# Perceiver block on one core: the context statistics of the second cross-attention move into the loop of the first

## What was changed

The separate loads and the VectorE work on them are removed from both later stages. In the first loop VectorE takes bn_stats of the next batch's rows at tiles 9, 10 and 12 (5, 4 and 4 of them), bn_aggr of the current batch's at tile 2 and stores the variance at tile 4. The first batch's bn_stats stand ahead of the loop. The load that refills a buffer waits for its bn_stats too. The power on GpSimd is made in the wide heads for all 16 batches, two for each pair and four in the last turn but one.

```diff
+    STATS_AT = {9: (0, 5), 10: (5, 9), 12: (9, KT)}
...
                 def reload_nat(b, j):
                     sp.wait_ge(nat_high, 2 * j - 2)
                     sp.wait_ge(nat_low, 2 * j - 2)
+                    sp.wait_ge(ctx_summed, 2 * j - 2)
                     load_nat(b, j)
...
+            def sum_context(dve, b, j, lo, hi):
+                if lo == 0:
+                    dve.wait_ge(nat_loaded[b], 16 * (j - b) + 32)
+                    if not (isinstance(j, int) and j == 0):
+                        dve.wait_ge(ctx_measured, 2 * j)
+                    dve.sem_inc(m.turns_dve, 1)
+                for k in range(lo, hi):
+                    ins = nc.vector.bn_stats(ctx6[:, k, :], m.ctx_nat[:, b, k, 0:DC])
+                if hi == KT:
+                    ins.then_inc(ctx_summed, 2)
+
+            def measure_context(dve, j):
+                dve.wait_ge(ctx_summed, 2 * j + 2)
+                dve.sem_inc(m.turns_dve, 1)
+                for k in range(KT):
+                    ins = nc.vector.bn_aggr(ctx_mv[:, k, :], ctx6[:, k, :])
+                ins.then_inc(ctx_measured, 1)
+
+            def keep_variance(dve, j):
+                dve.wait_ge(ctx_measured, 2 * j + 1)
+                out = m.ctx_ve[:].rearrange("p (b k) -> p b k", k=KT)[:, bass.ds(j, 1), :].rearrange("p o k -> p (o k)")
+                nc.vector.tensor_scalar(out, ctx_mv[:, :, 1], 1e-5, None, ALU.add).then_inc(ctx_measured, 1)
+
             def dve_batch(dve, t, b, first_pair, follow):
                 j, first = 2 * t + b, first_pair and b == 0
                 for k in range(KT):
+                    if k == 2:
+                        measure_context(dve, j)
+                    if k == 4:
+                        keep_variance(dve, j)
+                    if follow and k in STATS_AT:
+                        sum_context(dve, 1 - b, j + 1, *STATS_AT[k])
                     if k % 2 == 0:
...
                 split_T_high(dve, 1, 1)
+                sum_context(dve, 0, 0, 0, KT)
                 by_pair(dve, dve_batch)
...
 def wide_heads_stage(nc, m, dram):
...
-                for i in range(WIDE_STATS):
-                    context.load(sp, i)
...
-                    for i in range(WIDE_STATS):
-                        if (3 * i + 2) // 4 + 1 == t or (t == PAIRS - 1 and (3 * i + 2) // 4 + 1 > t):
-                            context.rstd(pool, i)
+                    if t + 1 < PAIRS:
+                        for j in range(2 * t, 2 * t + 2 if t + 2 < PAIRS else BATCHES):
+                            context.make(pool, j)
...
-                    measure(4 * t)
                     if t + 1 < PAIRS:
                         rope(t + 1, 0)
-                    measure(4 * t + 1)
                     if t + 1 < PAIRS:
                         rope(t + 1, 1)
                     for b in range(2):
                         sm.less_max(dve, b, 2 * t + b, 4 + b)
-                    measure(4 * t + 2)
                     sm.sum(dve, 0, 2 * t)
-                    measure(4 * t + 3)
                     sm.sum(dve, 1, 2 * t + 1)
...
 def experts_stage(...):
-                    if e % 4 == 2 and 2 <= e // 4 < n_stats:
-                        context.load(sp, e // 4)
...
-                    for k in range(3 * max(0, e - 3) // 4, 3 * max(0, e - 2) // 4):
-                        if k < 3 * n_stats:
-                            context.part(dve, k)
```

More of the change, by code:

```diff
@@ L218, in l0_stage @@
     ones_set = m.sem("l0_constants_set")
+    ctx_summed, ctx_measured = m.tally("ctx_summed").sem, m.tally("ctx_measured").sem
+    STATS_AT = {9: (0, 5), 10: (5, 9), 12: (9, KT)}
     ctxT_high, ctxT_low = m.sem("l0_ctxT_high_ready"), m.sem("l0_ctxT_low_ready")
@@ L243, in l0_stage @@
         recip = sb("recip", [P, H])
+        ctx6, ctx_mv = sb("ctx6", [P, KT, 6]), sb("ctx_mv", [P, KT, 2])
         on = m.mq0[0:DC + 1]
@@ L727, in _ @@
                 split_T_high(dve, 1, 1)
+                sum_context(dve, 0, 0, 0, KT)
                 by_pair(dve, dve_batch)
+                dve.wait_ge(ctx_measured, 2 * BATCHES)
                 for g in range(len(GROUPS)):
@@ L739, in l0_stage @@
         m.tally("ctx_loaded_" + n).close(32 * PAIRS)
+    for n in ("ctx_summed", "ctx_measured"):
+        m.tally(n).close(2 * BATCHES)
 HP = 8
@@ L1373, in set_rows @@
         pool.wait_ge(self.rows_set, 3)
[L1376 to L1433, removed]
-        self.nc.gpsimd.tensor_tensor(m.ctx_rstd[:, cols], m.ctx_ve[:, cols], m.nhalf[:, 0:KT], ALU.pow
[L1435 to L1444, removed]
@@ L1447, in wide_heads_stage, with __init__, make @@
+class ContextRstd:
+    def __init__(self, nc, m):
+        self.nc, self.m, self.done = nc, m, m.tally("rstd_of_rows_ready")
+    def make(self, pool, j):
+        m, cols = self.m, slice(j * KT, (j + 1) * KT)
+        self.nc.gpsimd.tensor_tensor(m.ctx_rstd[:, cols], m.ctx_ve[:, cols], m.nhalf[:, 0:KT], ALU.pow
+                                     ).then_inc(self.done.sem, 1)
 def wide_heads_stage(nc, m, dram):
@@ L1466, in wide_heads_stage @@
         oT = sb("oT", [P, HP, P])
-        context = ContextStats(nc, m, sb, dram, 0, WIDE_STATS)
+        context = ContextRstd(nc, m)
         w = m.wq_c, m.wk_c
@@ L1473, in wide_heads_stage @@
         with nc.Block() as block:
-            @block.sync
-            def _(sp):
-                for i in range(WIDE_STATS):
-                    context.load(sp, i)
             @block.tensor
@@ L1646, in divide @@
                                                 ALU.mult).then_inc(sm.probs_ready.sem, 1)
-                context.set_pads(pool)
                 for n in range(2):
@@ L1655, in _ @@
                     divide(t)
-                    for i in range(WIDE_STATS):
-                        if (3 * i + 2) // 4 + 1 == t or (t == PAIRS - 1 and (3 * i + 2) // 4 + 1 > t):
-                            context.rstd(pool, i)
+                    if t + 1 < PAIRS:
+                        for j in range(2 * t, 2 * t + 2 if t + 2 < PAIRS else BATCHES):
+                            context.make(pool, j)
+                context.done.wait(pool, BATCHES)
             @block.vector
@@ L1676, in attn_out @@
                     nc.vector.tensor_tensor(m.AO[:, t, :], ps[:, 6, 0:D], m.Y[:, t, :], ALU.add).then_inc(ao_ready, 1)
-                def measure(k):
-                    if k < 3 * WIDE_STATS:
-                        context.part(dve, k)
                 nc.vector.tensor_copy(oT[:], m.bv_c[:].unsqueeze(2).broadcast_to([P, HP, P])
@@ L1707, in wide_heads_stage @@
     sm.close()
-    context.close()
+    context.done.close(BATCHES)
 LAT = S
@@ L2352, in experts_stage @@
         gT = sb("gT", [E + 1, ROWS])
-        n_stats = BATCHES - WIDE_STATS if dram is not None else 0
-        if n_stats:
-            context = ContextStats(nc, m, sb, dram, WIDE_STATS, n_stats)
         probs, work = a[:, :, 0:E], w_[:, :, 0:E]
@@ L2365, in _ @@
                     fl.load(sp, i, i)
-                for i in range(min(2, n_stats)):
-                    context.load(sp, i)
                 for e in range(unroll, n_experts):
@@ L2449, in _ @@
                     fl.split(pool, e % unroll, e // unroll)
[L2450 to L2453, removed]
             @block.scalar
```

## The computation

```python
def _L0_xattn_ref(x, context, Wq, Wk, Wv, Wo, bo):      # 8 heads of 64
    q = (x @ Wq).reshape(B, Nq, HEADS, DIM_HEAD)
    k = (context @ Wk)...; v = (context @ Wv)...
    attn = softmax(einsum('bihd,bjhd->bhij', q, k) * SCALE)
    return einsum('bhij,bjhd->bihd', attn, v)... @ Wo + bo

def _L1_xattn_ref(x, latents, mask, ...):                # x is the context
    xn = layernorm(x, ln_x_g, ln_x_b)                    # mean and variance of each context row
    ln = layernorm(latents, ln_l_g, ln_l_b)
    ...

x = x + _L0_xattn_ref(_layernorm(x), ctx_768, ...)
x = x + _L0_attn_ref(_layernorm(x), ...)
x = x + _L0_ffn_ref(_layernorm(x), ...)                  # 16 heads of 64, then 31 experts of which 3 are gated
x = x + _L1_xattn_ref(ctx_768, _layernorm(x), ...)
x = x + _L1_attn_ref(_layernorm(x), ...)
x = x + _L1_ffn_ref(_layernorm(x), ...)
```

## Where the time went without the edit

| | |
|---|---|
| median of three runs | 1172.64 us (1168.25 to 1173.28) |
| profiled execution, its own time | 1166.11 us |
| its span | 1164.3 us |
| busy: TensorE, VectorE, ScalarE, GpSimd | 1077.6, 786.9, 567.4, 599.9 us |
| mean granted clock of TensorE | 0.968 |
| loop of the first cross-attention | from about 32 to 408 us of the span |
| wide heads | from about 488 to 616 us |

### Profiler output for the unedited kernel

One profiled execution on the slowest core, in us unless ns is written; L12 is line 12 of the kernel. 1 busy time (PEld: TensorE's weight loads), 2 busy tenths in 40 slices (PEclk: granted clock), 3 DMA queues, 4 the chain that ended last, 5 costly groups with the idle time before them and its releaser, 6 DMA issues. The chain is left out here.

```text
span 1164.3 us, 20648 instructions
## 1 busy us (share of the span) xinstructions
PE 1077.6 (93%) x7103; PEld 848.8 (73%) x7103; DVE 786.9 (68%) x1910; ACT 567.4 (49%) x988; POOL 599.9 (52%) x507
## 2 busy tenths in 40 slices
PE   6999999999999989899977999889999968989998
PEld 4667777777777757556655998668989855759897
DVE  5466777777867868599955799778888865831112
ACT  3577776777677734344442333353434323533431
POOL 5375776677757646256761243485656514420110
PEclk9899999999999989999997999899999989989999
DMA  6134132113111000112102233433535200021110
GB/s 139 43 101 128 43 78 48 42 42 84 42 42 43 1 0 1 43 44 65 44 2 62 62 84 88 108 87 86 126 90 129 65 1 1 1 55 37 37 37 18
DMA packets 115857, 65.56 MB, mean 56 GB/s; under 512 B 91356, under 2 KB 110920, under 8 KB 115784
## 3 DMA queue, kind: packets, MB, share of 16 engines
q1 hardware_dynamic: 115784, 64.62, 23.0%
HBM read 63.86 MB, written 0.52 MB: 55 GB/s over the span
## 5 line engine op out<-in xcount | busy, mean ns | idle before, releaser
L562 POOL TENSOR_TENSOR l_probs_low<-l_probs,l_probs_high 128x512 fp32r<-128x512 f32 x96 | 128.6, 1340 | 132.3 <-ACT l_probs L519 132.2
L518 ACT ACTIVATE l_probs_high<-ps 128x512 fp32r<-128x512 f32 (+1 forms) x208 | 124.7, 600 | 85.6 <-PE ps L400 84.2
L2534 DVE SCALAR_TENSOR_TENSOR X<-ps,gates,X 128x128 f32<-128x128 f32 x328 | 88.4, 342 | 114.3 <-PE ps L2405 114.1
L634 DVE TENSOR_REDUCE l_mx<-ps 128x1 fp32r<-128x1602 f32 x64 | 116.8, 1825 | 67.7 <-PE ps L377 67.7
L2462 ACT ACTIVATE e_hid<-ps,e_b 128x1024 f32<-128x1024 f32 x68 | 75.9, 1116 | 124.9 <-PE ps L2395 124.9
L662 DVE TENSOR_TENSOR l_probs_low<-l_probs,l_probs_high 128x512 fp32r<-128x512 f32 (+1 forms) x112 | 118.8, 1065 | 17.6 <-ACT l_probs L519 17.3
L2405 PEld LDWEIGHTS ps<-e_w,e_hid 128*128 128x128 f32 x1088 | 125.4, 192 | 5.3 <-ACT e_hid L2462 1.9
L2405 PE MATMUL ps<-e_w,e_hid 128*128 128x128 f32 x1088 | 127.1, 276 | 0.9 <-issue 0.9
L519 ACT ACTIVATE l_probs<-ps 128x512 f32<-128x512 f32 (+1 forms) x208 | 123.8, 595 | 0.0
L1853 POOL TENSOR_TENSOR l_krec<-l_n,nhalf 128x26 f32<-128x26 f32 x16 | 71.6, 4476 | 65.2 <-DVE l_n L2161 65.1
L398 PE MATMUL ps<-l_u_high,l_ctxT_high 97*128 97x512 f32 (+1 forms) x208 | 90.2, 434 | 1.3 <-issue 0.8
(11 more groups left out here) (376 smaller groups left out, 2446.2 us busy)
## 6 DMA issues: line engine op xcount, KB each, us to landing
l_ctxT<-in_ctxT SPq DMA_DIRECT2D x32, 600.4 KB, 4.8
ctx_nat<-in_ctx SPq DMA_DIRECT2D x16, 576.0 KB
l_ctx<-in_ctx SPq DMA_DIRECT2D x16, 576.0 KB
wide_context<-in_ctx SPq DMA_DIRECT2D x9, 576.0 KB
e_w<-in_w SPq DMA_DIRECT2D x18, 256.0 KB, 3.1
e_w<-in_w SPq DMA_DIRECT2D x64, 64.0 KB, 1.9
e_context<-in_ctx SPq DMA_DIRECT2D x7, 576.0 KB
X<-in_x SPq DMA_DIRECT2D x1, 512.0 KB, 3.8
```

Source lines behind the costliest of these rows:

```text
L518: nc.scalar.activation(ph[0:r, s, :], score, ACT.Exp).then_inc(probs_high, 1)
L562: return nc.gpsimd.tensor_tensor(out, x, high, ALU.subtract)
L634: nc.vector.tensor_reduce(mx[:, b, r:r + 1], ps[:, MAXB:MAXB + 4, :].rearrange("p c n -> p (c n)")[:, 0:CTX + 1], axis=AX.X, op=ALU.max).t ...
L2534: V.scalar_tensor_tensor(out=m.X[:, tile, :], in0=ps[:, bank + tile // 4, (tile % 4) * P:(tile % 4 + 1) * P], scalar=m.gates[:, tile, e:e ...
```

## Forecast, written ahead of the run

The prediction took TensorE as the limit of the loop and of nearly all stages the statistics leave. It summed 1172.6 + 18 (loop) + 1 (start) - 4 (wide heads) = 1187.6, so 1187 us, range 1173 to 1201.

## Timing with the edit

The edit cost 2.0% of the run time.

The kernel became slower: 1193.18 us (median of four runs, 1191.78 to 1200.26) against 1170.49 us (four runs, 1168.25 to 1173.28) of the kernel before. The ratio is 1.0205, 95% interval 1.0169 to 1.0241.

A forecast was written before the change was run, and what follows sets the result against it.

The forecast's parts named there:

- The even batches: Loop, tile 10: nine bn_stats in front of the low part TensorE already awaits; the whole 1.56 us lands on TensorE, taken as 1.6.
- 0.173 us apiece: Loop, VectorE: length of each bn_stats by rate of issue, seven taking 1.21 us; nine at tiles 9 and 10 take 1.56 us.
- The odd batches: Loop, tile 10: low part done at 227.82, used at 228.18; about 1.2 of 1.56 us exposed, taken as 1.0 us.
- this cover: Loop, odd batches: ScalarE's copies at tiles 11 and 12 hide some of the about 1.2 us exposed.
- The sum of the two: Loop: 1.6 + 1.0 us for a pair of even and odd batches, times seven: 18 us.
- the bn_aggr: Loop, tile 2: thirteen take 0.93 us on VectorE and mostly fit into waits for the rough scores.
- The later stages: Wide heads: half a microsecond less for each of eight pairs, 4 us, as TensorE and VectorE are both full; experts: nothing.
- The start: Ahead of the loop: the first batch's statistics add 1 us.
- this write: Loop, VectorE: about 0.3 us in the 3.5 us of added work a batch, beside 13 x 0.173 and 0.93.

## Afterwards

### Why the prediction was right, and where it was not

**The main cause.** The change makes the kernel 2% slower (1193.18 against 1170.49 us) mainly because nine bn_stats (the instructions that take the statistics of a context row) stand on VectorE in front of the low part of tile 10, which TensorE, the limit of that loop, needs next. In even batches TensorE already waited 0.72 us for it, and now waits 2.22 us. With the nine alone in their place, and every other statistic left out, the kernel took 1186.07 us; with none in the loop 1170.71 us; with all the statistics, but the bn_stats moved behind the low parts of tiles 10 and 12, 1177.35 us. So the place of the bn_stats costs about 16 us, the falls of TensorE's clock behind the long waits included. The other 7 us are the rest of the work, with bn_aggr and the variance still in front of the low parts of tiles 2 and 4; no run parts their amount from their place.

**The even batches.** The prediction said that the 1.56 us of bn_stats land on TensorE in full, and took 1.6 us. Its 0.173 us apiece divides the length of a row of seven by seven, with the tail of the last one in it; from start to start they are 0.16 us apart, 1.44 us for nine. At tile 10 the step is right (0.72 to 2.22 us, 1.5 more), but a wait of 0.64 us at tile 12 and 0.3 us more at tile 6 of the next batch, partly covered, were left out. The distance from an even batch's turning of maxima to the odd one's grew from 23.2 to 25.4 us where the clock did not fall: 2.2 us.

**The odd batches.** It took 1.0 us. They cost 0.3 us (23.4 to 23.7 us). TensorE does wait 0.84 us at tile 10 there and 0.4 us at tile 2 of the batch that follows, but before it waited for ScalarE a moment behind tile 10, twice about 0.45 us, and those waits are gone, as if ScalarE caught up while TensorE waits at tile 10. The prediction saw this cover and made it too small.

**The sum of the two** was close by luck: 2.6 us a pair against 2.5, times seven 18 against 17.5 us. The 2.6 us stood for the nine bn_stats alone; the bn_aggr were said to fit mostly into waits that were there. With the nine alone in the loop a pair without a fall of the clock grew by 1.5 us (24.6 + 23.5 against 23.2 + 23.4), with all the statistics by 2.5 (25.4 + 23.7). So the nine were priced 1.1 us too high, and the other four bn_stats, the bn_aggr and the variance, priced at nothing, cost 1.0.

**The clock was missing from the sum.** Behind five of the long waits the granted clock fell from 1.00, which is 2.4 GHz, towards the half of it, and each such pair took 1.2 us more, 6 us in the profiled execution. With four unused products in the wait the falls were gone and the kernel took 1189.85 us, 3.3 us less in spite of the added work. So of the 22.7 us some 3 to 6 are the clock in this loop. The Trainium skill, "TensorE: Matmul & The Clock Gate", Part 1: The HAM clock gate, says that "the default state is throttled, and activity releases the throttle"; the traces agree: with the wait open TensorE was busy for 1.24 of the 3 us ahead of a fall, and with the wait filled there was no fall. Why two of seven equal waits brought none stays open.

**The later stages.** The prediction expected 4 us from the wide heads and nothing from the experts. The traces of before and after show 1.7 and 0.8 us, and the timed runs show none of it: with the statistics gone from loop and later stages alike the ratio to before is 0.9992 (0.9969 to 1.0015). VectorE was busy for 10.70 of 11 us beside the wide heads, but so was TensorE, and it was TensorE that set the pace. That reading was right and the price too high: in the five profiled kernels that have no statistics there the stage took 0.8 to 1.7 us less than before. The experts' 0.8 us is no gain that repeats; with the same code their stage took from 0.9 us less to almost 5 us more than before, with more or less of it at the lower clock.

**The start.** One microsecond was taken for the first batch's statistics ahead of the loop, and its first scores came 0.9 us later. That is chance. In the trace these thirteen bn_stats start behind the first scores:

```profile
33.28 0.29 PEld L402 LDWEIGHTS ps<-l_u_high,l_ctxT_high 97*128 97x128 f32 x1 [0.99 <-issue]
34.49 2.17 DVE L667 BATCH_NORM_STATS2 l_ctx<-ctx_nat 128x6 f32<-128x96 f32 x13
```

VectorE stood 0.9 us later ahead of any of them (its first write of `l_u_high` starts at 17.04 us before and at 17.92 after), and with no statistics at all the first scores came later still, at 34.3 us against 32.4 before.

The prediction added 15 us and the kernel lost 22.7, because the prediction had no term for the clock (3 to 6 us) and took off 4 us for the wide heads that the timed runs do not show. Left open is which of the later falls of the clock belong to a change at all: the same unchanged stages behind the second cross-attention's start differ by 4.8 us between two profiled executions, ten runs without statistics spread over 9 us, and with the waits filled the loop was 6.5 us shorter but the whole only 3.3.

### What to carry to other kernels

An engine that is idle for a quarter of a loop is not free at each point of it. Before work is moved to it, find the instruction of it that the limiting engine waits for, and put the work behind that one: here the same statistics cost 23 us with their bn_stats in front and 7 with them behind. And look at how full the other engine is in the stage that is relieved: where TensorE is as busy as VectorE, emptying VectorE buys next to nothing. Where a wait on TensorE grows, ask also what the clock does behind it.

### What the runs showed of the hardware

**TensorE's clock fell behind waits of 2.2 us.** Before the change TensorE is busy for 340.16 of 344 us of this loop, and the clock stays at 1.00. In the kernel after it fell behind five of seven waits of about 2.2 us, in the kernel with the nine bn_stats alone behind four of seven; it did not fall behind those of 0.7 us, nor behind the 1.3 us that were left at tile 10 with the wait filled. A fall made the pair 1.2 us longer in the kernel after; in the kernel with the nine bn_stats alone 1.8 us, and 3.1 us where it lasted longer.

**A small VectorE write waited for the end of a GpSimd instruction.** The variance of 13 columns takes 0.17 us at its shortest in this loop, and 1.17 us in the median. In 14 of the 16 batches it ends 0.03 to 0.04 us behind a GpSimd subtraction that had started up to 0.54 us before it; in the other two no GpSimd instruction runs beside it, and it takes 0.17 us. Two examples from the kernel after:

```profile
325.33 1.28 POOL L566 TENSOR_TENSOR l_probs_low<-l_probs,l_probs_high 128x512 fp32r<-128x512 f32 x1
325.47 1.17 DVE L681 TENSOR_SCALAR ctx_ve<-l_ctx_mv 128x13 f32 x1
...
348.78 1.30 POOL L566 TENSOR_TENSOR l_u_low<-U,l_u_high 96x512 fp32r<-96x512 f32 x1
348.91 1.21 DVE L681 TENSOR_SCALAR ctx_ve<-l_ctx_mv 128x13 f32 x1
```

325.47 + 1.17 = 326.64 against 325.33 + 1.28 = 326.61, and 350.12 against 350.08. The bn_stats beside the same GpSimd work keep their 0.24 us (0.236 to 0.265). The prediction had 0.3 us for this write. No run took it away, so what its added 1.0 us (in the median batch) costs was not measured; it is inside the 7 us that are left with the bn_stats moved. The Trainium skill, "SBUF — State Buffer", section "SBUF: two separate sides", calls the pair of ports that the two engines share "an exclusive lock, not a bandwidth split"; the ends above agree with it.
